# First batch's rows and query projection ahead of the output projection, between two stages

## The diff under test

wq and its bias are loaded and waited for by themselves, then wo, the masks, and the rest. DVE starts with the first batch's statistics, scales wq, scales and rounds the first rows, rounds wq, and scales wo behind that. The constant tiles swqB and bqB are made on GpSimd. PE turns wq alone before the first queries; wo is rounded by ACT ahead of the heads and by DVE at head 7, and is turned by PE at heads 10 and 13 of batch 0 in bank 7, with two ACT copies at heads 12 and 15. The warming products fall from 40, 12 and 6 of bf16 to 8, 2 and 2 of 32-bit floats on other tiles.

```diff
@@
 HEADS, HD = 16, 32
-WARM = (40, 12, 6)
+WARM = (8, 2, 2)
@@
             sp.wait_ge(sem("a_done"), 4)
-            sp.dma_start(wst[:, 0], wq).then_inc(sem("wqo_in"), 16)
-            sp.dma_start(wst[:, 1], wo).then_inc(sem("wqo_in"), 16)
-            sp.dma_start(bqS[:], bq).then_inc(sem("wqo_in"), 16)
+            sp.dma_start(wst[:, 0], wq).then_inc(sem("wq_in"), 16)
+            sp.dma_start(bqS[:], bq).then_inc(sem("wq_in"), 16)
+            sp.dma_start(wst[:, 1], wo).then_inc(sem("wo_in"), 16)
+            for j in range(2):
+                sp.dma_start(maskS[0:S, j, 0:T], mask[j]).then_inc(sem(f"mask_in{j}"), 16)
                 sp.dma_start(t[0:S, :], src.partition_broadcast(S)).then_inc(sem("bvo_in"), 16)
-            sp.wait_ge(sem("wscale"), 1)
+            sp.wait_ge(sem("wscale"), 3)
             sp.dma_start(swoB[0:S, :], swo_dram.partition_broadcast(S)).then_inc(sem("bvo_in"), 16)
-            for j in range(2):
-                sp.dma_start(maskS[0:S, j, 0:T], mask[j]).then_inc(sem(f"mask_in{j}"), 16)
@@
                     x_out(b - 2)
+                if b == 1:
+                    g.wait_ge(sem("bvo_in"), 48)
@@
             norm_x(0)
+            g.wait_ge(sem("wq_in"), 32)
+            g.wait_ge(sem("wscale"), 1)
+            inv = float(HD) ** -0.5
+            for m in range(KC):
+                g.tensor_scalar(swqB[:, m, :], ones[:, 0:S], wsm[:, 1, 0, m:m + 1], inv, ALU.mult, ALU.mult)\
+                 .then_inc(sem("pool_setup"), 1)
+                g.tensor_scalar(bqB[:, m, :], ones[:, 0:S], bqS[:, m:m + 1], inv, ALU.mult, ALU.mult)\
+                 .then_inc(sem("pool_setup"), 1)
+            g.wait_ge(sem("pool_setup"), n[0] + HPC + 2 * KC)
             norm_x(1)
-            g.wait_ge(sem("bvo_in"), 48)
@@
             act.wait_ge(sem("a_done"), 4)
-            act.wait_ge(sem("wscale"), 2)
-            for w in range(2):
+            def round_projection(w):
+                act.wait_ge(sem("wscale"), 2 * w + 2)
                                    scale=wsm[:, 2, w, j:j + 1]).then_inc(sem("wq_round"), 1)
-            for i in range(0, 8, 2):
-                act.wait_ge(sem("wq_t"), i + 1)
-                act.copy(wqT[:, i // KC, i % KC, :], ps[:, i, 0:D // 2].bitcast(BF16)).then_inc(sem("wqT_act"), 1)
+            def copy_wo(half):
+                act.wait_ge(sem("wq_t"), KC + 2 * half + 2)
+                act.copy(wqT[:, 1, 2 * half:2 * half + 2, :].rearrange("p k n -> p (k n)"), ps[:, 7, :].bitcast(BF16))\
+                   .then_inc(sem("woT"), 1)
@@
                         turned_x(b + 1)
+                    if first and h_ in (12, 15):
+                        copy_wo(h_ // 15)
@@
-            act.wait_ge(sem("wq_t"), 8)
+            round_projection(0)
             turned_x(0)
+            for i in range(0, KC, 2):
+                act.wait_ge(sem("wq_t"), i + 1)
+                act.copy(wqT[:, 0, i, :], ps[:, i, 0:D // 2].bitcast(BF16)).then_inc(sem("wqT"), 1)
+            round_projection(1)
@@
             pe.wait_ge(sem("a_done"), 4)
-            for i in range(8):
-                w, k = divmod(i, KC)
+            def turn_projection(w, k, at):
                 for j in range(KC):
-                    mm = pe.transpose(ps[:, i, j * P // 2:(j + 1) * P // 2].bitcast(BF16),
-                                      wstb[:, w, j, k * P:(k + 1) * P], identb[:, :])
+                    mm = pe.transpose(at[:, j * P // 2:(j + 1) * P // 2].bitcast(BF16), wstb[:, w, j, k * P:(k + 1) * P],
+                                      identb[:, :])
                 mm.then_inc(sem("wq_t"), 1)
-            pe.wait_ge(sem("wqT_act"), 4)
-            pe.wait_ge(sem("wqT_dve"), 4)
@@
                 pe.wait_ge(sem("oT_out"), after(b + 1))
+                if not b:
+                    pe.wait_ge(sem("woT"), 2)
@@
                         turn_rows(xq2b, "xq2_t", b + 1)
+                    if h_ in (10, 13) and not b:
+                        if h_ == 10:
+                            pe.wait_ge(sem("q_taken"), 2)
+                        else:
+                            pe.wait_ge(sem("woT"), 1)
+                        for k in range(2):
+                            turn_projection(1, 2 * (h_ // 13) + k, ps[:, 7, k * 256:(k + 1) * 256])
@@
                 for i in range(products):
-                    pe.matmul(ps[:, 6, :], identb[:, :], wqT[:, i % 2, (i // 2) % KC, :], start=True, stop=True)
+                    pe.matmul(ps[:, 6, :], ident[:, :], CT[:, 0, 0:512],
+                              start=True, stop=True)
             turn_rows(xq2b, "xq2_t", 0)
+            for k in range(KC):
+                turn_projection(0, k, ps[:, k])
+            pe.wait_ge(sem("wqT"), KC)
@@
             ch = once
-            dve.wait_ge(sem("wqo_in"), 48)
-            for w in range(2):
-                for j in range(KC):
-                    ins = dve.tensor_reduce(wsm[:, 0, w, j:j + 1], wst[:, w, j, :], AX.X, ALU.max,
-                                            apply_absolute_value=True)
-            ch(ins)
-            dve.tensor_scalar(wsm[:, 1], wsm[:, 0], 1.0 / QMAX, 1e-8, ALU.mult, ALU.max).then_inc(sem("wscale"), 1)
-            dve.wait_ge(sem("wscale"), 1)
-            dve.reciprocal(wsm[:, 2], wsm[:, 1]).then_inc(sem("wscale"), 1)
-            dve.wait_ge(sem("wqo_in"), 48)
-            inv = float(HD) ** -0.5
-            for m in range(KC):
-                dve.tensor_scalar(swqB[:, m, :], ones[:, 0:S], wsm[:, 1, 0, m:m + 1], inv, ALU.mult, ALU.mult)
-                ch(dve.tensor_scalar(bqB[:, m, :], ones[:, 0:S], bqS[:, m:m + 1], inv, ALU.mult, ALU.mult))
-            for i in range(8):
-                dve.wait_ge(sem("wq_round"), i + 1)
-                dve.tensor_scalar(wstb[:, i // KC, i % KC, :], wst[:, i // KC, i % KC, :], MAGIC, None, ALU.subtract)\
-                   .then_inc(sem("wq_b"), 1)
-            for i in range(1, 8, 2):
-                dve.wait_ge(sem("wq_t"), i + 1)
-                dve.tensor_copy(wqT[:, i // KC, i % KC, :], ps[:, i, 0:D // 2].bitcast(BF16)).then_inc(sem("wqT_dve"), 1)
-            dve.wait_ge(sem("bvo_in"), 48)
@@
             def finish5(b):
+                if not b:
+                    dve.wait_ge(sem("bvo_in"), 48)
@@
                                              accum_out=nmx[0:S, h_:h_ + 1]).then_inc(sem(f"masked{q}"), 1)
+                    if h_ == 7 and not b:
+                        round_projection(1)
@@
+            def projection_scale(w):
+                for j in range(KC):
+                    ins = dve.tensor_reduce(wsm[:, 0, w, j:j + 1], wst[:, w, j, :], AX.X, ALU.max,
+                                            apply_absolute_value=True)
+                ch(ins)
+                dve.tensor_scalar(wsm[:, 1, w], wsm[:, 0, w], 1.0 / QMAX, 1e-8, ALU.mult, ALU.max).then_inc(sem("wscale"), 1)
+                dve.wait_ge(sem("wscale"), 2 * w + 1)
+                dve.reciprocal(wsm[:, 2, w], wsm[:, 1, w]).then_inc(sem("wscale"), 1)
+            def round_projection(w):
+                for j in range(KC):
+                    dve.wait_ge(sem("wq_round"), w * KC + j + 1)
+                    dve.tensor_scalar(wstb[:, w, j, :], wst[:, w, j, :], MAGIC, None, ALU.subtract).then_inc(sem("wq_b"), 1)
                      11: (prep_rescale, 1, finish3, -1), 15: (finish4, -1, prep_stats, 2)}
-            for step in (prep_stats, prep_scale, prep_round, prep_rescale):
-                step(0)
+            prep_stats(0)
+            dve.wait_ge(sem("wq_in"), 32)
+            projection_scale(0)
+            prep_scale(0)
+            prep_round(0)
+            round_projection(0)
+            for i in range(1, KC, 2):
+                dve.wait_ge(sem("wq_t"), i + 1)
+                dve.tensor_copy(wqT[:, 0, i, :], ps[:, i, 0:D // 2].bitcast(BF16)).then_inc(sem("wqT"), 1)
+            dve.wait_ge(sem("wo_in"), 16)
+            projection_scale(1)
+            prep_rescale(0)
```

## What the kernel has to compute

```python
def _quant_weight(w):
    s = jnp.maximum(jnp.max(jnp.abs(w), axis=1, keepdims=True) / 127.0, EPS)
    q = jnp.clip(jnp.round(w / s), -127.0, 127.0)
    return (q, s)
def _w8a8_linear(x, w, b):
    qx, sx = _dyn_quant(x)                  # the same by rows of x
    qw, sw = _quant_weight(w)
    return jnp.einsum('bnc,oc->bno', qx, qw) * (sx * sw[:, 0]) + b
# after x + _L0_xattn_ref(...) and x + _L0_ffn_ref(...), with x = _layernorm(x):
q = _w8a8_linear(x, wq, bq)                 # 16 heads of 32
k = cond @ wk.T + bk                        # 361 context rows
v = cond @ wv.T + bv
attn = softmax(scores(q, k) * inv_sqrt_d + mask)
x = x + _w8a8_linear(attn @ v, wo, bo)      # then a mixture of experts, 2 of 8
```

## Baseline

| what | value |
|---|---|
| median of three executions | 718.23 us |
| profiled execution: its time, its span | 719.32 us, 717.4 us |
| granted TensorE clock, mean of the span | 0.884 |
| busy: PE, PEld, DVE, ACT, POOL | 527.6, 373.8, 367.5, 296.6, 180.0 us |
| stage one ends, first products of stage two's scores | 297.4 us, 337.1 us |

### One profiled run, no edit

One profiled execution on the slowest core, in us unless ns is written; L12 is line 12 of the kernel. 1 busy time (PEld: TensorE's weight loads), 2 busy tenths in 40 slices (PEclk: granted clock), 3 DMA queues, 4 the chain that ended last, 5 costly groups with the idle time before them and its releaser, 6 DMA issues. The chain is left out here.

```text
span 717.4 us, 11182 instructions
## 1 busy us (share of the span) xinstructions
PE 527.6 (74%) x3590; PEld 373.8 (52%) x3590; DVE 367.5 (51%) x962; ACT 296.6 (41%) x631; POOL 180.0 (25%) x211
## 2 busy tenths in 40 slices
PE   0070569999999999548999999994172089999991
PEld 0040557677777777323776666672172055555540
DVE  5727747755865766263578878762521032222220
ACT  4056623444344343042798888891010022222220
POOL 1001013222322321104244444423104502222221
PEclk9995779999999999859899999997555589999996
DMA  8959600000000000310122222421402524455534
GB/s 334 423 177 348 206 0 12 11 0 11 11 0 11 11 0 1 125 21 23 29 80 87 81 89 91 131 84 42 173 0 67 153 50 88 88 90 89 90 44 121
DMA packets 23076, 62.60 MB, mean 87 GB/s; under 512 B 3938, under 2 KB 9858, under 8 KB 20986
## 3 DMA queue, kind: packets, MB, share of 16 engines
q1 hardware_dynamic: 18622, 53.47, 22.1%
q0 software_dynamic: 4416, 8.63, 7.5%
HBM read 46.40 MB, written 17.32 MB: 89 GB/s over the span
## 5 line engine op out<-in xcount | busy, mean ns | idle before, releaser
L605 ACT ACTIVATE pE<-sN,nmx 100x361 f32<-100x361 f32 x128 | 77.7, 607 | 6.0 <-DVE nmx L1184 5.6
L1184 DVE CUSTOM_DVE_ANT_0 sN<-ps,maskS 100x361 f32<-100x361 f32 x128 | 61.9, 531 | 14.6 <-PE ps L793 6.1
L932 PE MATMUL ps<-VS,hTe 118*128 x120 | 56.7, 609 | 5.5 <-ACT hTe L643 5.5
L801 PE MATMUL ps<-ident,pE 100*121 100x100 f32 x384 | 57.5, 282 | 1.8 <-ACT pT L596 1.3
L801 PEld LDWEIGHTS ps<-ident,pE 100*121 100x121 f32 x384 | 47.5, 188 | 21.5 <-issue 20.4
L506 POOL DMA_INDIRECT sums_out<-yb,backI x20 | 31.1, 1554 | 108.2 <-ACT yb L653 104.4
L596 ACT COPY pT<-ps 121x300 f32<-121x300 f32 x128 | 51.8, 405 | 13.2 <-PE ps L801 12.6
L1296 DVE TENSOR_TENSOR hb<-ps,b1B 128x352 f32<-128x352 f32 x20 | 10.5, 524 | 87.6 <-PE ps L918 87.6
L918 PE MATMUL ps<-CT,xT 128*128 x160 | 52.5, 472 | 2.0 <-DVE xT L1282 2.0
L918 PEld LDWEIGHTS ps<-CT,xT 128*128 128x128 f32 x160 | 31.1, 196 | 24.7 <-issue 12.5
L1065 DVE TENSOR_REDUCE tk<-h 100x1 f32<-100x512 f32 x32 | 20.0, 680 | 39.6 <-ACT h L556 39.5
(11 more groups left out here) (237 smaller groups left out, 1181.5 us busy)
## 6 DMA issues: line engine op xcount, KB each, us to landing
VS<-in_w SPq DMA_DIRECT2D x8, 1024.0 KB, 9.1
CT<-in_ctxT SPq DMA_DIRECT2D x8, 728.0 KB, 16.4
CT<-in_ew SPq DMA_DIRECT2D x8, 704.0 KB
VS<-in_ew SPq DMA_DIRECT2D x8, 672.0 KB
slots_in<-zeros SPq DMA_DIRECT2D x5, 1056.0 KB, 12.4
xin<-slots_in SPq DMA_DIRECT2D x20, 264.0 KB, 3.4
XR<-in_x SPq DMA_DIRECT2D x1, 1600.0 KB
summB<-summary_rows SPq DMA_DIRECT2D x8, 200.0 KB
```

The costliest lines, as they stand in the source:

```text
L605: act.activation(pE[0:S, q, 0:T], sN[0:S, q, 0:T], ACT.Exp, scale=-1.0, bias=nmx[0:S, h_:h_ + 1], accum_out=sums[0:S, j, h_:h_ + 1]).then_ ...
L801: mm = pe.transpose(ps[0:TC, 4 + r, c * S:(c + 1) * S], pE[0:S, h_ % HPC, c * TC:(c + 1) * TC], ident[0:S, 0:S])
L932: mm = pe.matmul(ps[:, 7 - j, :], hTe[0:EC, 1 - j, c, :], vs(e)[0:EC, c * D:(c + 1) * D], start=(c == 0), stop=(c == 2))
L1184: dve.tensor_tensor_reduce(out=sN[0:S, q, 0:T], in0=ps[0:S, q, 0:T], in1=maskS[0:S, j, 0:T], scale=-1.0, scalar=3.4e38, op0=ALU.add, op1=A ...
```

## On the chip

The kernel now needs 2.4% less time.

The changed kernel takes 702.36 us in the median (700.7 to 703.2, four executions) against 719.37 (718.14 to 722.27, four executions): the ratio is 0.9763, with a 95% interval from 0.973 to 0.9795. That is 17.0 us less, where 14 us had been forecast; the forecast was reckoned from the 718.23 us of the first three executions, and from there it is 15.9 us.

The account below looks back on a forecast made before the run. With no engine full, a chain of waits between feed-forward and attention set the time: 19.8 us gained, less 2.5 (wo's work) and 3 (clock), about 14 net. Predicted 704.2 us, 8 in 10 between 700.0 and 709.5.

Parts of the forecast that it names:

- 14 us had been forecast: Whole kernel: net gain about 14 us, from 19.8 us off the chain less 2.5 and 3 us given back.
- The chain between the stages: Feed-forward to attention: waits, reductions, rounding and turning before the first scores; these move from 337.1 to about 317.3, gaining 19.8 us.
- The terms as written: New chain's steps: weight and bias at 302.7, then 305.5, 308.8, 311.3, 314.1, rescale 0.9, GpSimd 2.1, first scores about 317.3.
- DVE's reductions: Start of the new chain: one weight lands 4.8 us after issue, at 302.2, say 302.7 with the bias; half the reductions follow.
- wo's reductions: On DVE ahead of the rescale: output projection's four reductions and scale, 2.8 us, ending at 314.1, hide the query products.
- The first rows were to leave the chain: Between the stages: first rows are normalised while the weights load, taking them off the chain; no separate size given.
- Only one projection was to stand before the first scores: Between the stages: only the query projection precedes first scores, halving reductions to 2.4 us and ACT rounding to 2.9 us.
- 2.5 us of wo's work: First batch: output projection's DVE rounding (1.7 us), 16 PE turns and two ACT copies; 2.5 us given back.
- 3 us were to be lost: First batch: with 8 warming products before a gap, more runs at 1.2 GHz than after 40; 3 us lost.
- The strongest way to no gain: TensorE stays at 1.2 GHz all first batch; 18 us of PE work doubled, all gain lost, kernel ends at 720 us.
- the clock's term: The loss of 3 us taken for more of the first batch running at 1.2 GHz.

## Looking back

### Why the prediction was right, and which of its steps was not

The main cause of the 17.0 us is the order of the work between the stages, shown by the traces and by putting its parts back one at a time. From the end of stage one to the first scores the kernel before took 39.7 us and the changed one takes 19.4. Fewer warming products (PE products whose results nothing uses) are no gain by themselves: with them cut from 40, 12 and 6 to 8, 2 and 2 in the kernel before, the first scores stayed at 39.8 us and the kernel took 723.89 us, 0.5% more. They do come into it once the rows are ready earlier. With the wait for the reload of wo's scales moved to its first use in the kernel before, the first scores came at 34.2 us with the short warming and at 37.05 with the long one, whose products held ready rows up for 3.6 us.

- **The chain between the stages was foreseen to shrink by 19.8 us, with first scores 19.9 us after the stage before.** It shrank by 20.35 us, to 19.4. The terms as written add up to 19.7 us after the stage, 0.2 less than the sum says. The steps, which were summed from the durations of the old trace, came within half a microsecond: DVE's reductions were due 5.3 us after the stage and began at 5.1; wo's reductions were to end, with their scale, at 16.7 and did at 16.3; the first scores were due at 19.9 and began at 19.4.
- **The first rows were to leave the chain.** Put back behind the weights in the changed kernel, without any wait for the reload of wo's scales, they cost 10.2 us again (first scores at 29.6 us, 710.74 us in all, ratio to the kernel before 0.9875 against 0.9763): statistics, GpSimd, DVE, PE, ACT and the queries are 12.8 us one behind the other. In the kernel before, the wait for that reload came on top: moved away from the rows in the kernel before with short warming, it took the first scores from 39.8 to 34.2 us. These parts overlap, so they are not to be summed.
- **Only one projection was to stand before the first scores.** With wo turned ahead of the queries again the first scores came 6.6 us later and stage two ended 4.3 us later (705.02 us; by the times alone the step is not resolved).
- **2.5 us of wo's work were to be given back inside the batches.** Batches 0 and 1 took 35.7 us in the changed kernel and 33.5 with wo outside them: 2.2 us, of which only 0.6 lay in the first batch, where the forecast had put them, and 1.6 in the second.
- **3 us were to be lost as more of batch 0 would run at 1.2 GHz. This step failed.** The kernel before was granted 0.76 of the clock from 342 to 356 us after 40 warming products, and the prediction took it that fewer would make this worse. The changed kernel had 1.00 over all of batch 0: its clock fell for the queries (0.51), after PE had been idle for 2.89 us, and was back at 319 us, as the first scores began. In the kernel before PE was idle for 1.4 us ahead of the rows, and the clock fell at 333 and again at 343. With all 58 products kept and only the wait for the reload of wo's scales moved to its first use, that idle stretch was gone, the clock stayed at 1.00 and batch 0 took 15.2 us instead of 18.0. So the number of products did not settle the clock of batch 0, and in these profiles the clock gave back about 2.8 us where a loss of 3 was forecast. Why it fell at 343 us stays open: PE was busy for 6.58 us of the 8 before that, and for 6.12 in the kernel in which it did not fall. Each of these is one profiled execution; over ten executions that kernel with the wait moved took 0.57% less than the kernel before, 4.1 us (2.1 to 6.1), of which the first scores explain 2.7. With no warming at all the clock did cost something: with none left in the changed kernel, the clock was 0.50 for 15 us of batch 0, that batch took 4.4 us more, and the kernel 706.77 us (the intervals of its ratio and of the changed kernel's just overlap).
- **The strongest way to no gain priced a first batch at 1.2 GHz with 18 us.** It cost 4.4 us in the changed kernel without warming and 4.1 us in the kernel before with short warming (22.1 against 18.0 us, and there part of it ran at that clock already). PE is not the only limit of batch 0, which has little of the other batches' last steps, and the clock came back inside it.

The sum of stage two is then 20.35 (chain), 2.8 (clock) and minus 2.2 (wo's work), 20.95 us, against 20.82 in the traces. The median of the whole kernel moved by 17.0 us, and by no more than 19.4 if one goes to the end of the interval. The rest lies in stages one and three, whose code the change leaves alone: in the two profiled executions they took 2.7 and 1.5 us more. Over all eight profiles stage one ended anywhere from 297.1 to 300.1 us, so one such pair says little. Stage three took 218.2 us in the profile of the kernel before and 219.0 to 219.8 in the seven others, so that profile was a quick one there. The forecast of 14 us of net gain was short of stage two's 20.8 by almost 7 us, nearly all of it the clock's term. With stage two's gain alone the kernel would have taken about 698.6 us, below the 700.0 that the forecast gave as its lower end. That the measured time lies 2 us from the forecast is therefore in part luck: two misses of opposite sign, the clock's and this one.

The page "TensorE: Matmul & The Clock Gate" of the Trainium skill, section "What's actually happening", says that the throttled clock is the default and that activity lifts it. The runs of the changed kernel agree in that: 0.50 for the first 15 us of batch 0 without warming, 1.00 with it. They add that a busy engine was not at once a fast one: PE was busy 17.57 us of 19 at 0.50 in the kernel before with short warming.

What was not tried: the new order of the work with the 40, 12 and 6 warming products kept, taking wo's four reductions, 2.8 us with their scale, from ahead of the first rescale, and a changed kernel with its first rows early but the wait for wo's scales kept.

### What to carry to other kernels

Between two stages, count the chain from the last wait of one to the first full work of the other, and give the long, thin chains over many engines the time in which the loads travel; work whose result is needed only later belongs behind it, even if it then costs 2 us in the full part. A wait that guards several loads should stand at the first use of each: a reload of one projection's scales held up rows that never read them. Judge warming products by two numbers together, when the next real work starts and what clock that work is granted: 40 of them held ready rows up for 3.6 us in one kernel, and none at all cost 4.4 us of the first batch in another.

### What the runs showed of the hardware

- The granted clock can differ 10 us after the place where two kernels differ. In the kernel before it fell from 1.00 to 0.50 at 343 us; with the first rows turned straight behind the warming products, at 330 us, it did not. What made it fall is not shown.
- Once low, the clock stayed low under a busy PE: 0.50 for 15 us with PE busy 12.78 us of them, and for 19 us with 17.57.
- The store of wo's scales, 512 values of 4 bytes from a column layout, kept the reload that waits for its landing back for 9.6 us in the kernel before (issued at 310.2, the reload at 319.8) and for 9.0 in the changed one. The page "DMA: Bandwidth & Descriptors" of the Trainium skill, section "Rules for kernel authors", says that a non-contiguous last dimension becomes one descriptor per element. The trace agrees: between 311 and 312 us the kernel before moved 528 packets, all under 512 bytes, and nothing else. But these packets began at 311.1 and were through by 311.5; the other 8 us passed behind them, and what filled them no run shows.
